# Layernorms around a state-space mixer: six tiles normalised during the attention's end, the mixer's output produced turned, and the mean taken out by the query weight

## The diff under test

- GpSimd normalises tiles 0 to 5 ahead of the branch behind the attention; VectorE does tiles 6 and 7. ScalarE gives 1/std as exp(-0.5 ln(v + eps)) instead of a square root and VectorE's reciprocal.
- The conv banks are projected and worked off in another order (`XC_ORDER`), ScalarE's work there is reordered, and the conv bias moves into the silu.
- X1 is also turned (`turn_x1`, `x1t_copy`). The output projection of the other batches' rows has its features on the partitions and is added to that turned copy, which is split and used without layernorm: the queries' weight has its mean over the rows taken out (`ps_centre`), and the row's scale cancels in the division by the norm. Only the own 128 rows are normalised and turned as before.
- x_dbl takes two sets of columns instead of three (B and C share sets with delta and the first 16 channels, a shuffle lines them up), and the sum over the states goes in four matmuls on 32 partitions each.
- 14 filler transposes are gone, and the query norms' square root and reciprocal are an Ln and an Exp.

```diff
+        XC_ORDER = ((0, 0), (2, 0), (1, 0), (0, 1), (1, 1), (2, 1), (3, 0), (3, 1))
+        CONV_STEPS = tuple((c, n) for c, n in XC_ORDER if c != CONV_POOL)
+        EARLY = 6
...
+        def out_rows(n):
+
+            return slice(OWN if n == 0 else HALF, HALF * (n + 1))
+
+        def out_part(n, d):
+
+            return rot[2 * n + d][:, out_rows(n).start - HALF * n:HALF]
+
+        def x1t_tiles(g):
+
+            return range(1, 2) if g == 0 else range(2 * g, 2 * g + 2)
+
+        def x1t_copy(eng, g):
+            tiles = x1t_tiles(g)
+            rows = slice(P * tiles.start, P * tiles.stop)
+            return eng.copy(X1T[:, :, rows].rearrange("p c (t j) -> p t c j", j=P),
+                            x1t_bank[g][:, 0:2 * P * len(tiles)].rearrange("p (t c j) -> p t c j", c=NC, j=P))
...
+            for t in range(EARLY):
+                pool.wait_ge(rstd2_ready, 1 + t // 4)
+                pool.tensor_scalar(XN2[:, t, :], X1[:, t, :], mv[:, t, 0:1], rstd[:, t:t + 1], ALU.subtract, ALU.mult
+                                   ).then_inc(xn_early, 1)
...
+            pool.memset(row_mean, 1.0 / D).then_inc(c3_ready, 1)
+
+            pool.wait_ge(tap_last, xc_done(CONV_POOL, 1))
...
+            split_weight(wqkvh[:, :, D:], wqkvl[:, :, D:], wqkv_s[:, :, D:], w3_split, NC * WIN_PIECES)
+            pool.wait_ge(centre_ready, 1)
+            split_weight(wqkvh[:, :, 0:D], wqkvl[:, :, 0:D], wqkv_s[:, :, 0:D], w3_split, NC * WIN_PIECES + 1)
...
+            def inverse_std(first, n, k):
+
+                act.wait_ge(aggr_step, NT + first + n)
+                act.activation(std[:, first:first + n], mv[:, first:first + n, 1], ACT.Ln, bias=eps_c[:, :]).then_inc(ln_std_ready, 1)
+                act.wait_ge(ln_std_ready, NT + k)
+                act.activation(rstd[:, first:first + n], std[:, first:first + n], ACT.Exp, scale=-0.5).then_inc(rstd2_ready, 1)
...
                     exp(g + 1)
                 turned(g)
+                if g == GROUPS - 2:
+                    inverse_std(0, 4, 1)
+                if g == GROUPS - 1:
+                    inverse_std(4, 2, 2)
+            for g in range(2):
+                act.wait_ge(x1t_mm, g + 1)
+                x1t_copy(act, (1, 0)[g]).then_inc(x1t_ready, 1)
...
-            act.preload_act_table(ACT.Sqrt)
-            act.wait_ge(aggr_step, 2 * NT)
-            act.activation(std[:, :], mv[:, :, 1], ACT.Sqrt, bias=eps_c[:, :]).then_inc(ln_std_ready, NT)
-            for g in range(NT // 2):
+            inverse_std(6, 1, 3)
+            ln_evac(1, 0)
+            inverse_std(7, 1, 4)
+            for g in range(1, NT // 2):
                 ln_evac(1, g)
-            act.wait_ge(bb_mm, 1)
-            act.activation(qgn, bank[3][:, 0:NC], ACT.Sqrt).then_inc(qg_std, 1)
...
+            def conv_input(c, n):
+
+                act.wait_ge(xc_mm, xc_done(c, n))
+                act.activation(CV[:, c, HALF * n:HALF * n + HALF], xc_bank[2 * c + n], ACT.Copy,
+                               scale=tap_weight(c, TAPS - 1)).then_inc(tap_last, 1)
...
-                act.activation(XCS[:, c, :], CV[:, c, :], ACT.Silu).then_inc(xcs_ready, 1)
...
-            conv_input(0)
-            conv_input(1)
+            conv_input(0, 0)
+            act.wait_ge(bb_mm, 1)
+            act.activation(qgn, bank[2][:, 0:NC], ACT.Ln).then_inc(qg_std, 1)
+            act.wait_ge(qg_std, 1)
+            act.activation(qgn, qgn, ACT.Exp, scale=0.5).then_inc(qg_std, 1)
+            for c, n in XC_ORDER[1:5]:
+                conv_input(c, n)
+                if (c, n) in ((2, 0), (1, 0)):
+                    g = 3 if (c, n) == (1, 0) else 2
+                    act.wait_ge(x1t_mm, g + 1)
+                    x1t_copy(act, g).then_inc(x1t_ready, 1)
             conv_tap(0)
+            conv_input(2, 1)
+            conv_input(3, 0)
+            act.preload_act_table(ACT.Silu)
+            conv_silu(CONV_ORDER[0])
             conv_tap(1)
-            conv_input(2)
+            conv_input(3, 1)
             conv_tap(2)
-            conv_silu(CONV_ORDER[0])
-            conv_input(3)
             conv_silu(CONV_ORDER[1])
             z_silu(0)
             conv_silu(CONV_ORDER[2])
...
-            for t in range(NT - 2):
-                ln_std(2, t)
-            ln_evac(2, 0)
-            ln_evac(2, 1)
-            ln_std(2, NT - 2)
-            ln_std(2, NT - 1)
-            ln_evac(2, 2)
+            def high3(k):
+                n, d = k // 2, k % 2
+                act.wait_ge(sum_ready, k + 1)
+                act.copy(XNH[:, d, out_rows(n)], X1T[:, d, out_rows(n)]).then_inc(xnh_ready, 1)
+
+            act.wait_ge(aggr_step, 2 * NT + 1)
+            act.activation(std[:, 0:1], mv[:, 0:1, 1], ACT.Ln, bias=eps_c[:, :]).then_inc(ln_std_ready, 1)
+            act.wait_ge(ln_std_ready, NT + 5)
+            act.activation(rstd[:, 0:1], std[:, 0:1], ACT.Exp, scale=-0.5).then_inc(rstd2_ready, 1)
+            high3(0)
+            high3(1)
+            act.wait_ge(xnt_mm, NT + 1)
+            act.copy(XNH[:, :, 0:OWN], ps_own_turned.rearrange("p (c j) -> p c j", c=NC)).then_inc(xnh_ready, 1)
+            high3(2)
+            high3(3)
             queries3(0)
-            ln_evac(2, 3)
             act.wait_ge(kv3_mm, 1)
             act.copy(V3, ps_v3).then_inc(v3_ready, 1)
             queries3(1)
 
             act.wait_ge(sim_mm, 1)
-            act.activation(n2, ps_n2, ACT.Sqrt).then_inc(n2_std, 1)
+            act.activation(n2, ps_n2, ACT.Ln).then_inc(n2_std, 1)
+            act.wait_ge(n2_std, 1)
+            act.activation(rn, n2, ACT.Exp, scale=-0.5).then_inc(n2_std, 1)
...
-            dve.wait_ge(ln_std_ready, 2 * NT)
-            dve.reciprocal(rstd[:, :], std[:, :]).then_inc(ln_rstd, NT)
-            for t in range(NT):
-                ln_apply(1, t, XN2)
             dve.tensor_tensor(qsq, qg, qg, ALU.mult).then_inc(qg_step, 1)
-            for g in range(NT // 2):
+            dve.wait_ge(rstd2_ready, 3)
+            ln_apply(1, EARLY, XN2)
+            ln_low(1, 0)
+            dve.wait_ge(rstd2_ready, 4)
+            ln_apply(1, EARLY + 1, XN2)
+            for g in range(1, NT // 2):
                 ln_low(1, g)
...
+            for c, n in CONV_STEPS:
+                dve.wait_ge(tap_last, xc_done(c, n))
...
             dve.wait_ge(abs_ready, 1)
-            dve.tensor_scalar(t_relu, x_delta, 0.0, None, ALU.max).then_inc(ssm_step, 1)
-            dve.wait_ge(dbl_mm, 3)
-            dve.tensor_copy(dBx, x_first).then_inc(ssm_step, 1)
+            dve.tensor_scalar(t_relu, delta_B, 0.0, None, ALU.max).then_inc(ssm_step, 1)
+            dve.wait_ge(dbl_mm, 2)
+            dve.tensor_copy(c_first, C_first).then_inc(ssm_step, 1)
             dve.wait_ge(ssm_step, 2)
-            dve.tensor_tensor(du, dBx, x_B, ALU.mult).then_inc(ssm_step, 1)
+            dve.tensor_tensor(du, c_first, delta_B, ALU.mult).then_inc(ssm_step, 1)
+
+            dve.wait_ge(ssm_step, 3)
+            dve.stream_shuffle(dBx, du, [(n + N_ST) % GR for n in range(GR)]).then_inc(ssm_step, 1)
             dve.wait_ge(sp_step, 1)
             dve.tensor_tensor(delta, t_ln, t_relu, ALU.add).then_inc(delta_ready, 1)
             dve.wait_ge(delta_ready, 1)
-            dve.wait_ge(ssm_step, 3)
-            dve.tensor_tensor(dBx, delta, du, ALU.mult).then_inc(ssm_step, 1)
+            dve.wait_ge(ssm_step, 4)
+            dve.tensor_tensor(dBx, delta, dBx, ALU.mult).then_inc(ssm_step, 1)
 
             dve.wait_ge(dA_ready, 1)
             dve.memset(dA.rearrange("p (b s) -> p b s", s=S)[:, :, 0:1], 0.0).then_inc(ssm_step, 1)
-            dve.wait_ge(ssm_step, 5)
+            dve.wait_ge(ssm_step, 6)
             dve.tensor_tensor_scan(hs, dA, dBx, 0.0, ALU.mult, ALU.add).then_inc(ssm_step, 1)
-            dve.wait_ge(ssm_step, 6)
-            dve.tensor_tensor(hC, hs, x_C, ALU.mult).then_inc(ssm_step, 1)
+            dve.wait_ge(ssm_step, 7)
+            dve.tensor_tensor(hC, hs, c_first, ALU.mult).then_inc(ssm_step, 1)
+            dve.wait_ge(centre_mm, 1)
+            dve.tensor_tensor(wqkv_s[:, :, 0:D], wqkv_s[:, :, 0:D], ps_centre.unsqueeze(1).broadcast_to([P, NC, D]),
+                              ALU.subtract).then_inc(centre_ready, 1)
 
             dve.wait_ge(xcs_ready, EC)
+            dve.wait_ge(y_mm, 1)
             for n in range(2):
                 cols = slice(HALF * n, HALF * n + HALF)
-                dve.wait_ge(y_mm, n + 1)
+                ys = psS[n][:, :].rearrange("p (g k) -> p g k", g=2)[:, :, GT:]
                 for c in range(EC):
-                    dve.scalar_tensor_tensor(CV[:, c, cols], XCS[:, c, cols], vec[:, V_D + c:V_D + c + 1],
-                                             psS[1][:, cols], ALU.mult, ALU.add).then_inc(y_step, 1)
+                    dve.scalar_tensor_tensor(CV[:, c, cols].rearrange("p (g k) -> p g k", g=2),
+                                             XCS[:, c, cols].rearrange("p (g k) -> p g k", g=2), vec[:, V_D + c:V_D + c + 1],
```

(201 more changed lines are left out.)

105 lines of the change are left out of this document (36 added, 69 removed).

## The computation

```python
def _layernorm(x, axis=-1, eps=1e-05):
    m = jnp.mean(x, axis=axis, keepdims=True)
    v = jnp.var(x, axis=axis, keepdims=True)
    return (x - m) / jnp.sqrt(v + eps)

# x (16, 64, 256), context (16, 1024, 256); 16 heads of 16
def _L0_xattn_ref(...): ...   # cross attention over 1024 keys, then @ wo + bo

def _L0_attn_ref(x, W_in, conv_w, conv_b, W_x, A_log, D, W_out):   # the mixer
    xc, z = jnp.split(jnp.einsum('bld,ed->ble', x, W_in), 2, axis=-1)      # 512 channels each
    xc = _silu(depthwise_conv4(xc, conv_w) + conv_b)
    x_dbl = jnp.einsum('ble,fe->blf', xc, W_x)                            # 33 columns
    delta, Bm, C = softplus(x_dbl[..., :1]), x_dbl[..., 1:17], x_dbl[..., 17:]
    deltaA, dBx = jnp.exp(delta * -jnp.exp(A_log)), delta * Bm * xc[..., :16]
    h = scan(deltaA * h + dBx); y = (h * C).sum(-1)[..., None]
    return jnp.einsum('ble,de->bld', (y + xc * D) * _silu(z), W_out)

def _L0_ffn_ref(x, g_info, W_qkv, W_proj, b_proj):
    q, k, v = split(x @ W_qkv)                                             # heads of 16
    sim = (qg_n[None, None] * (q_pure / norm(q_pure))).sum(-1).mean(-1)   # all rows of all batches
    sim = (sim - sim.min()) / (sim.max() - sim.min())
    pos = sim > 0.9                # then attention within a batch, keys split by pos
    return out @ W_proj + b_proj

x = x + _L0_xattn_ref(_layernorm(x), ctx_1024, ctx_1024, mask, ...)
x = x + _L0_attn_ref(_layernorm(x), ...)
x = x + _L0_ffn_ref(_layernorm(x), ...)
```

## Baseline

| | |
|---|---|
| time, median of 3 (lowest, highest) | 237.6 us (236.58, 239.0) |
| the profiled execution | 237.21 us, span 235.4 us on the slowest core |
| busy share of the span | PE 90%, VectorE 77%, ScalarE 67%, GpSimd 45% |
| the chain that ended last, by engine | PE 60%, VectorE 19%, ScalarE 11% |
| last X1 tile written, first input projection | 153.1 us, 158.06 us |
| VectorE's last conv step, last conv silu | end at 176.37 us, 177.46 us |
| first y step of VectorE, first output projection | 185.64 us, 190.33 us |
| first query projection of the last block | 205.38 us |
| granted TensorE clock, mean of a core | 0.985 to 0.993 |

### Its profile

The page is one execution under the profiler, slowest core; times in us unless marked ns, Lnnn a source line. Parts: engine busy times, 40 slices in busy tenths (PEclk is TensorE's granted clock), DMA queues, the critical chain, the costliest instruction groups (busy, mean ns, idle before and its releaser), DMA issues.

```text
span 235.4 us, 5763 instructions; the slowest of 8 cores (234.1 to 235.4 us)
## 1 busy us (share of the span) xinstructions
PE 210.8 (90%) x2102; PEld 169.0 (72%) x2102; DVE 181.8 (77%) x612; ACT 157.8 (67%) x429; POOL 105.9 (45%) x134
## 2 busy tenths in 40 slices
PE   0581999999999999999999899879799999999974
PEld 0331868788888888888888788658656888885852
DVE  1475866898889889989989978688695498962693
ACT  2307536989999999999999996447968441364331
POOL 0040403997999762995713234170792052052040
PEclk9998699999999999999999999999999999999999
DMA  6999463302243046221100000040000000000000
GB/s 126 256 278 267 159 197 40 92 1 92 89 144 86 1 127 188 70 70 67 44 28 3 3 0 4 1 138 0 0 0 3 0 0 3 0 0 3 1 0 25
DMA packets 7875, 15.33 MB, mean 65 GB/s; under 512 B 1440, under 2 KB 4768, under 8 KB 7840
## 3 DMA queue, kind: packets, MB, share of 16 engines
q1 hardware_dynamic: 7840, 14.89, 23.0%
HBM read 14.75 MB, written 0.13 MB: 63 GB/s over the span
## 4 chain that ended last, share of the span: by engine, by line
PE 60%; DVE 19%; ACT 11%; DMA 4%; issue 3%; SPq 1%; POOL 1%; POOLq 0%; DVEq 0%; ACTq 0%
PE psT L1696 10%; PE psOK L1522 9%; PE psOK L1530 8%; PE psOK L1710 6%; PE psS L1680 5%; DMA arena<-wk 4%; DVE arena L1343 4%; PE psS L1807 4%; ACT arena L822 3%; PE psT L1807 2%; PE psOK L1731 2%; DVE arena L1094 2%; DVE stat L1082 2%; PE psOK L1718 2%; PE psOK L1807 2%
## 5 line engine op out<-in xcount | busy, mean ns | idle before, releaser
L822 ACT ACTIVATE arena<-arena 128x256 f32<-128x256 f32 x112 | 55.5, 502 | 0.7 <-DVE arena L1190 0.7
L1190 DVE CUSTOM_DVE_ANT_0 arena<-psS,arena 128x256 f32<-128x256 f32 x128 | 46.6, 421 | 3.9 <-issue 3.9
L597 POOL TENSOR_TENSOR cl<-arena,ch 128x1024 fp32r<-128x1024 f32 x8 | 19.7, 2460 | 37.9 <-DVE ch L1136 37.9
L830 ACT COPY arena<-psT 128x512 f32<-128x512 f32 x64 | 33.8, 580 | 2.4 <-PE psT L1696 1.9
L1696 PE MATMUL psT<-cst,arena 128*128 128x128 f32 x256 | 33.4, 273 | 0.9 <-ACT arena L830 0.9
L1696 PEld LDWEIGHTS psT<-cst,arena 128*128 128x128 f32 x256 | 29.2, 140 | 3.9 <-ACT arena L830 1.6
L646 POOL TENSOR_TENSOR arena<-arena,cst 128x256 f32<-128x256 f32 x16 | 9.8, 616 | 33.1 <-DVE arena L1196 33.0
L822 ACT ACTIVATION_READ_ACCUMULATOR arena<-arena 128x1 f32 x112 | 21.7, 194 | 0.0
L1530 PE MATMUL psOK<-wvh,ch 128*128 128x256 f32 x64 | 19.7, 308 | 0.0
L1630 PE MATMUL psT<-cst,arena 128*128 128x128 f32 x32 | 6.4, 353 | 14.1 <-DMA vec<-vecs 8.1
L1530 PE MATMUL psOK<-wvl,ch 128*128 128x256 f32 x64 | 18.3, 286 | 0.0
(11 more groups left out here) (258 smaller groups left out, 553.5 us busy)
## 6 DMA issues: line engine op xcount, KB each, us to landing
arena<-ctx_tail SPq DMA_DIRECT2D x8, 512.0 KB, 4.3
win_then_head<-mask_head SPq DMA_DIRECT2D x8, 384.0 KB, 4.0
arena<-mask_tail SPq DMA_DIRECT2D x8, 256.0 KB, 6.4
X<-x SPq DMA_DIRECT2D x4, 256.0 KB, 6.6
win_then_head<-winT SPq DMA_DIRECT2D x1, 1024.0 KB, 12.7
arena<-wqkv SPq DMA_DIRECT2D x1, 768.0 KB, 4.4
late_weights<-woutT SPq DMA_DIRECT2D x1, 512.0 KB, 16.1
arena<-wq SPq DMA_DIRECT2D x1, 256.0 KB, 6.1
```

The source lines that it names most:

```text
L597: pool.tensor_tensor(cl[h][:, :, :], ctx_t[h], ch[h][:, :, :].bitcast(F32), ALU.subtract).then_inc(cl_ready, 1)
L822: act.activation(SM[g % 2][:, k, :], SM[g % 2][:, k, :], ACT.Exp, bias=least(g, k), scale=-1.0, accum_out=sums[:, g % 4, k:k + 1]).then_in ...
L830: act.copy(PT[g % 2][:, 2 * h:2 * h + 2].rearrange("p k t q -> p (k t q)"), psT[h][:, :]).then_inc(pt_ready, 1)
L1190: dve.tensor_tensor_reduce(SM[g % 2][:, k, :], ps_s[k][:, TAIL * (g % 2):TAIL * (g % 2) + TAIL], msk_b[s % 2][:, TAIL * j:TAIL * j + TAIL] ...
```

## Timing with the edit

Slower: a run takes 1.5% more time than it did.

| | before | after |
|---|---|---|
| time, median of 10 each | 237.63 us (236.54 to 239.69) | 241.33 us (240.6 to 242.11) |
| ratio, 95% interval | | 1.0151 (1.0116 to 1.0185) |
| spans of the 8 cores | 234.1 to 235.4 us | 235.7 to 240.3 us |
| mean granted clock of a core | 0.985 to 0.993 | 0.962 to 0.983 |

In the experiments, executions in which one die was disturbed (261 to 264 us; one of the kernel before, three of changed kernels) are left out.

A forecast was written before the change was run, and what follows sets the result against it. The prediction took a chain from about 150 us through input projection, convolution, scan, mixer's output and last queries to set the end; -0.6 + 2.0 - 0.2 - 1.9 - 0.4 = -1.1 us gave 236.5 us, range 233.6 to 239.0.

The forecast's parts named there:

- the sum itself: Whole chain from about 150 us: -0.6 + 2.0 - 0.2 - 1.9 - 0.4 = -1.1 us, so 237.6 becomes 236.5 us.
- a gain of 0.2 us: Scan and mixer: fewer x_dbl matmuls, the centring matmul and a shorter row sum nearly cancel, 0.2 us gained.
- The entry: Up to the first input projection: GpSimd normalises six tiles at 1.05 us each until 156.0, 0.6 us gained.
- The convolution: First projection to last silu: late taps and GpSimd's adds make it 21.4 us instead of 19.4, 2.0 us lost.
- The mixer's output: Output projection and queries: no turns interrupt, second queries no longer wait for the last layernorm, 1.9 us gained.
- The norm's reciprocal: At the queries' norms: the reciprocal of 0.95 us becomes an Exp, 0.4 us gained.
- The way to slower that was named: GpSimd 1.5 us a tile, late taps on the path, 1 us less mixer gain: 240.1 us; slower by over 1%: 0.16.

## Review

### Why the prediction was wrong

It forecast 236.5 us (-1.1 us, most likely within 1%); the change took 241.33 against 237.63 us, 1.5% slower and outside the range up to 239.0. **The main cause is the stage between the attention's last sum and the last conv silu, which went from 24.3 to 28.6 us (29.7 on the slowest core). It lost 2.3 us because ScalarE's new program order hands GpSimd its tap products late, 1.6 us or more because TensorE, whose waits at the entry are no longer filled with transposes, went on at 1.2 GHz, and 0.4 us because GpSimd's normalising is slow.** The parts were measured separately: with idle TensorE filled by transposes that nobody reads, and nothing else changed, the stage took 27.05 us and the kernel 239.3 us; with the tap products early, the first z unit ahead of the x_dbl matmuls, and the entry filled, the stage took 24.8 us and the kernel 236.45 us, a tie with the one before (236.76 us on that chip). The step that failed is the sum itself: it had no term for TensorE's clock, a gain where the entry lost, and a gain for a reciprocal that was off the path; of the loss it had only the 2.0 us of the convolution.

- **The half clock, missing from the sum.** The prediction had no term for it; before, the granted clock was 1.00 in every stretch from 150 us on. The change took out 14 filler transposes and let TensorE wait 1.60 and 1.75 us for two pairs of tiles, and in the stretch of the first projections the clock then was 0.50 on the slowest core and 0.72 to 0.77 on the seven others: the first unit of six matmuls took up to 2.91 us instead of 1.64. With 25 transposes in the two waits it was 1.00 there on all eight cores. The Trainium skill, "TensorE: Matmul & The Clock Gate", section "What's actually happening", says that the array's clock stands at half by default and that activity releases it. By that rule an idle TensorE can fall back to half clock, and the trace agrees (0.50 unfilled, 1.00 filled). GpSimd's slowness isn't needed for it: with VectorE normalising all tiles and no fillers the clock fell at the entry on seven of eight cores too. The profile before had what was needed to ask: 14 transposes that nobody reads, 1.69 us of them, in TensorE's wait for the layernorm.
- **A second fall, on some cores.** From the last silu to the first y step the sum had a gain of 0.2 us. At full clock the step took 8.44 instead of 8.2 us, a small loss, and on cores 4 and 7, where the clock fell again after TensorE's wait for the last silus (0.74 in the stretch from 180 to 186 us), 9.9 and 10.06. The time is that of the slowest of eight cores, and these two were the slowest: 238.9 and 240.3 us, against 235.7 for core 1. Without the 1.6 us of that fall the slowest core would have needed about 238.7 us (240.3 - 1.6, an estimate), so a loss on two cores of eight was paid almost in full.
- **The entry, with the wrong sign.** A gain of 0.6 us was forecast from an estimate of 1.05 us a tile for GpSimd. It took 1.21, so six tiles ended at 156.57 instead of 156.0; at full clock the first projection came 5.33 us after the last X1 tile instead of 4.94, a loss of 0.4, and 6.66 on the slowest core. The estimate leaned on two small operations, of 8 and 128 columns; a nearer row, eight GpSimd tensor_scalars on 128x256 int32, had 1.08 us each, and was short too. With all tiles back on VectorE, and no other edit, the kernel took 239.78 us; on the one core that kept the full clock the first projection then came after 4.45 us, so the entry had a gain of 0.5 us to give that GpSimd's pace and the clock took away.
- **The convolution, right at full clock.** 21.4 us from the first projection to the last silu were forecast by counting through ScalarE's queue; with a full clock it was 21.7 us, against 19.4 before (and 23.0 on the slowest core of the change, which started at half clock). GpSimd was said to end at 19.3 and ended at 19.5. But the way back was misjudged at first: with only the two tap products moved forward the stage took 30.4 us, since ScalarE's first z silu then waited 3.94 us for a z unit that stands behind the x_dbl matmuls. With that unit moved too, and the entry filled, it was 19.5 us, and the loss was gone.
- **The mixer's output, right.** A gain of 1.9 us was forecast, 1.8 came (29.49 to 27.72 us from the first y step to the queries' norms), and it was there in each run: 27.7 us in every variant that was measured.
- **The norm's reciprocal, wrong.** 0.4 us were counted for an Exp of 0.31 us in place of a reciprocal of 0.95 us. Nothing came: the matmul that reads the ratio of the query products to those norms began 2.90 us after the norms' first matmul in both kernels (218.03 - 215.13 and 223.13 - 220.23). TensorE has a set of scores between them, and the chain of waits of both kernels goes through those for 1.01 us, not through the norm. The ratio was ready sooner, 2.39 us after the norms' first matmul instead of 2.74, but in both kernels still before the scores were done. The reciprocal was off the path.
- **The way to slower that was named.** 240.1 us were given for a GpSimd that needs 1.5 us a tile, late taps and 1 us less from the mixer. The measured 241.33 lies near that by luck: a tile took 1.21 us and the mixer's gain came in full, and the clock, which that way didn't have, did the rest.

Left open: how much a z unit moved forward would bring without the tap products was not tried, nor whether the kernel gains with the turned output alone and the old entry. Nor was the second wait filled in the kernel that tied: after the last silus its clock was 0.72 to 0.94 on all eight cores, and the step to the first y took 9.0 to 9.35 us instead of 8.45. The 14 old transposes alone were never put back; the fillers that held the clock were 25 at the entry.

### What to carry to other kernels

An idle engine that is lent some work at a boundary must be counted at its own pace for the same tile, not scaled from small operations: here it was 1.21 us against some 0.35 us on VectorE, and TensorE waited. When filler work is removed or a wait is lengthened ahead of dense matmuls, put a term for TensorE's clock into the sum, and take it from the slowest core, since here only some cores fell. When one instruction is moved in an in-order queue, follow the next instruction too: what stood harmless behind a late one may now be the wait.

### What the hardware showed unexpectedly

- The same program kept its full clock in a stretch on some cores and not on others: after the change, the step from silu to y took 8.44 us on six cores and 9.9 and 10.06 on two. The Trainium skill, "TensorE: Matmul & The Clock Gate", section "What's actually happening", says that the point at which the clock changes isn't tied to the kernel's start and that the same kernel shows it at different matmuls from run to run; the spread of the cores here (235.7 to 240.3 us, before 234.1 to 235.4) goes with that, here between the cores of one launch.
- With VectorE normalising, the clock fell before the first projections instead of under them on seven cores (0.73 to 0.92 from 150 to 156 us), and the whole stage still took 27.2 to 27.4 us there, against 26.2 on the core that kept it.
- The half clock also reached the serial end: on core 4 it was 0.74 from 228 to 234 us after the change, and its last stage took 20.9 us, against 20.1 to 20.3 before the change.
- The sum over the states, as matmuls on 32 partitions each, took 0.69 us for its 8 pieces on the chain, instead of 1.73 on 128 partitions.
